# Attention scores in strips of 32 rows, and head outputs with tokens on partitions, in a fused audio block

### Which function is being tuned?

```python
h = tok(x)                       # (64, 62, 256): tanh(pair @ Wd.T + bd) @ Wp.T + bp, layernorm
n = layernorm(h)
latent = (n @ Wk + n @ Wv) @ W_down_kv          # 64 columns
qh, kh, vh = heads(n @ Wq), heads(latent @ W_up_k), heads(latent @ W_up_v)
scores = clip(einsum('bhqd,bhkd->bhqk', qh, kh) / 16, -1e4, 1e4) * decay[q, k]
attn = softmax(clip(scores, -1e4, 1e4))
h = h + einsum('bhqk,bhkd->bhqd', attn, vh).reshape(B, S, D) @ Wo
h = h + gated_experts(layernorm(h))             # relu(x @ W1 + b1) @ W2 + b2, 4 experts
```

### What was edited?

The array is split in four strips of 32 rows for the scores instead of two of 64: one product now makes two heads (62 keys each, 124 columns) instead of four, there are 16 products a tile instead of 8, and they go to four PSUM banks. The mask has two columns instead of four, so the keys are expanded in two copies. The head outputs are made with tokens on partitions: the turned probabilities are the weights (64 columns) and the values move (32 columns), 16 products a tile as before. VectorE scales them there by the inverted sums, two turns put their columns on partitions, ScalarE rounds the high part from PSUM and VectorE subtracts it for the low part. Spreading, turning and copying the inverted sums is gone, and GpSimd's low part too. Some PSUM banks change places, the second norm's turn stands behind the first expert product in all steps, and the projection stands later in the steps 9 to 29.

```diff
-HPQ = 4
+ROW_TILES, HPT = 4, 2
...
 def y_bank(t):
-    return 5 if t >= 2 * FAST else 7 if t % 2 and t < 8 else 0
+    return 3 if t >= 2 * FAST else 7 if t in (1, 3, 5) else 1 if t == 2 * FAST - 1 else 0
...
 def h_bank(gi):
-    return 5 if gi >= KF * FAST or gi % 2 == 0 else 1
+    return 3 if gi >= KF * FAST or gi % 2 == 0 else 1
...
-    return (0, 5)[i % 2] if i <= LINEAR else (0, 5, 6)[(i - LINEAR) % 3]
+    return (0, 3)[i % 2] if i <= LINEAR else (0, 5, 6)[(i - LINEAR) % 3]
...
+        sc_cols = slice(D, D + KD * HPT * S)
+        ps_sc = [psum[:, b, sc_cols].rearrange("p (m c) -> p m c", m=KD) for b in range(4, 8)]
+        ps_sc_h = psum[:, 4:8, sc_cols].rearrange("p b (h k) -> p b h k", k=S)
+        ps_pT = psum[:, 4:6, :]
...
+        ps_heads = psum[:, 7, 0:D]
...
# GpSimd
-                if tile_in(n5):
-                    pool.wait_ge(oT_hi_ok, n5 + 1)
-                    nc.gpsimd.tensor_tensor(oT_lo[:, :, :], oT[:, :, :], oT_hi[:, :, :].bitcast(F32), ALU.subtract).then_inc(oT_lo_ok, 1)
...
# ScalarE
-                for h in range(HPQ):
+                for h in range(HPT):
                     last = nc.scalar.activation(k_exp[:, :, :, h, :].rearrange("p m b t -> p (m b) t"),
                                                 ps_qk.rearrange("p m (b t) -> p (m b) t", t=S), ACT.Copy, scale=headmask[:, h:h + 1])
...
+            def round_heads(n5):
+                if not tile_in(n5):
+                    return
+                act.wait_ge(heads_turned, n5 + 1)
+                after(act, at_sum, n5)
+                nc.scalar.activation(oT_hi[:, :, :], ps_oT, ACT.Copy).then_inc(oT_hi_ok, 1)
...
-                    act.wait_ge(inv_turned, n5 + 1)
-                    after(act, oT_ok, n5)
-                    nc.scalar.activation(inv_T[:, :, :], ps_inv, ACT.Copy).then_inc(inv_T_ok, 1)
...
-                    for m in range(KD):
-                        last = nc.scalar.activation(
-                            inv_x[:, m, :, :, :], row_inv[:, :].rearrange("p (o m h) -> p m o h", m=KD, o=2)[:, m, :, :].unsqueeze(3).broadcast_to([P, 2, HPQ, DH]),
-                            ACT.Copy)
...
# VectorE
                 dve.wait_ge(pv_sum, n + 1)
-                dve.wait_ge(inv_T_ok, n + 1)
-                after(dve, oT_lo_ok, n)
-                nc.vector.tensor_tensor(oT[:, :, :], ps_oT, inv_T[:, :, :], ALU.mult).then_inc(oT_ok, 1)
+                dve.wait_ge(inv_ok, n + 1)
+                after(dve, heads_turned, n)
+                nc.vector.tensor_tensor(heads[:, :].rearrange("p (h d) -> p h d", d=DH), ps_heads.rearrange("p (h d) -> p h d", d=DH),
+                                        row_inv[:, :].unsqueeze(2).broadcast_to([P, HEADS, DH]), ALU.mult).then_inc(heads_ok, 1)
+
+            def heads_lo(n):
+                if not tile_in(n):
+                    return
+                dve.wait_ge(oT_hi_ok, n + 1)
+                nc.vector.tensor_tensor(oT_lo[:, :, :], ps_oT, oT_hi[:, :, :].bitcast(F32), ALU.subtract).then_inc(oT_lo_ok, 1)
...
# TensorE
+            def turn_heads(n5):
+                if not tile_in(n5):
+                    return
+                pe.wait_ge(heads_ok, n5 + 1)
+                for k in range(KD):
+                    last = nc.tensor.transpose(ps_oT[:, k, :], heads[:, k * P:(k + 1) * P], ident[:, :])
+                last.then_inc(heads_turned, 1)
...
                     after(pe, pT_ok, n5)
+                    after(pe, v_ok, min(n3, TILES))
+                    after(pe, h1_ok, n5)
+                    pe.wait_ge(y_cent, min(2 * (s - 1), 6))
                     for m in range(KD):
-                        for odd in range(2):
-                            for clip in range(2):
-                                rows = slice(HALF * odd, HALF * (odd + 1))
-                                last = nc.tensor.matmul(ps_sc[HALF * clip:HALF * (clip + 1), odd, m, :, :].rearrange("p h k -> p (h k)"),
+                        for clip in range(2):
+                            for r in range(ROW_TILES):
+                                rows = slice(2 * DH * r, 2 * DH * (r + 1))
+                                last = nc.tensor.matmul(ps_sc[r][HALF * clip:HALF * (clip + 1), m, :],
                                                         q_sb[rows, m, 2 * (n4 % 2) + clip, :],
                                                         k_exp[rows, m, 2 * (n4 % 2) + clip, :, :].rearrange("p h k -> p (h k)"), start=True, stop=True)
                     last.then_inc(sc_sum, 1)
-                if tile_in(n6) and s > SPARSE:
-                    turn_second(n6, n3)
...
                 first_layer(ua)
-                if tile_in(n6) and s <= SPARSE:
-                    turn_second(n6, n3)
+                if tile_in(n6):
+                    turn_second(n6, n3, n4)
...
-                    pe.wait_ge(inv_x_ok, n5 + 1)
-                    after(pe, x2_lo_ok, min(n6 + 1, TILES))
-                    after(pe, v_ok, min(n3, TILES))
-                    for m in range(KD):
-                        last = nc.tensor.transpose(ps_inv[:, m, :], inv_x[:, m, :, :, :].rearrange("p o h d -> p (o h d)"), ident[:, :])
-                    last.then_inc(inv_turned, 1)
...
-                    for m in range(KD):
-                        for clip in range(2):
-                            cols = slice(HALF * clip, HALF * (clip + 1))
-                            for j in range(HEADS // 4):
-                                last = nc.tensor.matmul(ps_oT[32 * j:32 * (j + 1), m, cols], v_bd[:, n5 % 2, 4 * m + j, clip, :, :].rearrange("p e d -> p (e d)"),
-                                                        pT[:, 4 * (j // 2) + 2 * m + j % 2, cols], start=True, stop=True)
+                    for j in range(ROW_TILES):
+                        for m in range(KD):
+                            for clip in range(2):
+                                rows, block = slice(HALF * clip, HALF * (clip + 1)), 2 * j + m
+                                last = nc.tensor.matmul(ps_heads[rows, 2 * DH * block:2 * DH * (block + 1)], pT[:, block, rows],
+                                                        v_bd[:, n5 % 2, 4 * m + j, clip, :, :].rearrange("p e d -> p (e d)"), start=True, stop=True)
                     last.then_inc(pv_sum, 1)
...
                 if ramp:
-                    front_end(y1, 0)
+                    front_end(y1, KF * FAST)
+                    turn_heads(n5)
                     hidden(turned[2], 0)
                 else:
                     hidden(turned[1], 0)
                 if dense:
                     second_layer(ua)
+                if not ramp:
+                    turn_heads(n5)
                 front_end(ym, turned[0] + 1 if turned[0] is not None else GROUPS)
                 first_layer(uc)
-                if s >= SPARSE:
+                if dense:
                     project(n5)
                 if not ramp:
                     hidden(turned[2], 0)
                 second_layer(ub if dense else ua)
+                if SPARSE <= s < DENSE:
+                    project(n5)
```

More of the change, by code:

```diff
@@ L202, in build @@
         decay = sb("decay", [P, S], stack=pa)
-        headmask = sb("headmask", [P, HPQ], stack=pa)
+        headmask = sb("headmask", [P, HPT], stack=pa)
         y_stats = sb("y_stats", [P, 6], stack=pa)
@@ L222, in build @@
         q_sb = sb("q_sb", [P, KD, 4, HALF], stack=pa)
-        k_exp = sb("k_exp", [P, KD, 4, HPQ, S], stack=pa)
+        k_exp = sb("k_exp", [P, KD, 4, HPT, S], stack=pa)
         v_bd = sb("v_bd", [P, 2, HEADS // 2, 2, 2, DH], stack=pa)
@@ L229, in build @@
         pT = sb("pT", [P, HEADS // 2, P], stack=pa)
-        inv_x = sb("inv_x", [P, KD, 2, HPQ, DH], stack=pa)
-        inv_T = sb("inv_T", [P, KD, P], stack=pa)
-        oT = sb("oT", [P, KD, P], stack=pa)
+        heads = sb("heads", [P, D], stack=pa)
         oT_hi = sb("oT_hi", [P, KD, P], F32R, pa)
@@ L252, in build @@
         ps_qk = psum[:, 2, 0:KD * PC].rearrange("p (m c) -> p m c", m=KD)
-        ps_sc = psum[:, 3:5, 0:2 * HPQ * S].rearrange("p b (m h k) -> p b m h k", m=KD, k=S)
-        ps_sc_h = psum[:, 3:5, 0:2 * HPQ * S].rearrange("p b (h k) -> p b h k", k=S)
-        ps_pT = psum[:, 3:5, :]
+        sc_cols = slice(D, D + KD * HPT * S)
+        ps_sc = [psum[:, b, sc_cols].rearrange("p (m c) -> p m c", m=KD) for b in range(4, 8)]
+        ps_sc_h = psum[:, 4:8, sc_cols].rearrange("p b (h k) -> p b h k", k=S)
+        ps_pT = psum[:, 4:6, :]
         ps_xT = psum[:, 6, 0:KD * P]
@@ L259, in build @@
         ps_oT = psum[:, 7, 0:KD * P].rearrange("p (m c) -> p m c", m=KD)
-        ps_inv = psum[:, 6, 0:KD * P].rearrange("p (m c) -> p m c", m=KD)
+        ps_heads = psum[:, 7, 0:D]
         ps_at = psum[:, 7, 0:D]
@@ L284, in build @@
         probs_ok, sum_ok, inv_ok, p_turned, pT_ok = (sem(s) for s in ("probs_ok", "sum_ok", "inv_ok", "p_turned", "pT_ok"))
-        inv_x_ok, inv_turned, inv_T_ok = (sem(s) for s in ("inv_x_ok", "inv_turned", "inv_T_ok"))
```

(58 more changed lines are left out.)

### What did one profiled run look like?

One profiled execution on the slowest core, in us unless ns is written; L12 is line 12 of the kernel. 1 busy time (PEld: TensorE's weight loads), 2 busy tenths in 40 slices (PEclk: granted clock), 3 DMA queues, 4 the chain that ended last, 5 costly groups with the idle time before them and its releaser, 6 DMA issues.

```text
span 1101.3 us, 22331 instructions
## 1 busy us (share of the span) xinstructions
PE 1061.3 (96%) x8956; PEld 986.4 (90%) x8956; DVE 640.7 (58%) x1313; ACT 628.0 (57%) x1304; POOL 289.9 (26%) x352
## 2 busy tenths in 40 slices
PE   8988799999999998899999999999999999999997
PEld 8877799999999987798999999999999999999997
DVE  4667777777787787686654323336554654344333
ACT  5656676677777766676754544444444444444443
POOL 4767544444545434532210010100000000000000
PEclk9999999999999999999999999999999999999999
DMA  6111001111100004002111111131111111223111
GB/s 222 56 58 57 19 21 38 38 39 39 38 19 22 20 20 152 20 21 104 31 38 61 52 37 38 63 125 38 37 45 68 37 38 37 57 66 101 57 56 38
DMA packets 29514, 58.50 MB, mean 53 GB/s; under 512 B 3426, under 2 KB 19812, under 8 KB 28388
## 3 DMA queue, kind: packets, MB, share of 16 engines
q1 hardware_dynamic: 29412, 57.09, 16.1%
HBM read 44.89 MB, written 12.19 MB: 52 GB/s over the span
## 4 chain that ended last, share of the span: by engine, by line
PE 78%; DVE 9%; POOL 5%; ACT 3%; issue 3%; DMA 2%; SPq 0%; DVEq 0%; ACTq 0%
PE psum L1078 24%; PE psum L1079 23%; PE psum L1080 23%; PE psum L1224 2%; DVE probs L989 2%; DVE row_max L984 2%; DMA x_raw<-in_xT_dram 2%; DVE fh_lo L853 1%; PE psum L1252 1%; ACT fh_hi L656 1%; PE psum L1290 1%; PE psum L1199 1%; POOL oT_lo L553 1%; ACT psum L650 1%; POOL h_rstd L576 1%
## 5 line engine op out<-in xcount | busy, mean ns | idle before, releaser
L853 DVE TENSOR_TENSOR fh_lo<-psum,fh_hi 128x496 fp32r<-128x496 f32 x256 | 172.5, 674 | 336.1 <-ACT fh_hi L656 336.1
L1078 PE MATMUL psum<-we_hi,fh_hi 128*128 128x256 f32 x1024 | 290.2, 283 | 3.9 <-DVE fh_lo L853 3.5
L1079 PE MATMUL psum<-we_lo,fh_hi 128*128 128x256 f32 x1024 | 289.1, 282 | 0.0
L1080 PE MATMUL psum<-we_hi,fh_lo 128*128 128x256 f32 x1024 | 289.1, 282 | 0.0
L652 ACT ACTIVATE psum<-psum,b1T 128x496 f32<-128x496 f32 x168 | 109.1, 649 | 245.9 <-PE psum L1080 245.9
L1078 PE MATMUL psum<-x_hi,we_hi 128*128 128x248 f32 (+1 forms) x688 | 231.6, 337 | 5.1 <-DVE fh_lo L853 2.9
L1079 PE MATMUL psum<-x_lo,we_hi 128*128 128x248 f32 (+1 forms) x688 | 228.6, 332 | 0.0
L1080 PE MATMUL psum<-x_hi,we_lo 128*128 128x248 f32 (+1 forms) x688 | 228.1, 332 | 0.0
L1078 PEld LDWEIGHTS psum<-we_hi,fh_hi 128*128 128x128 f32 x1024 | 194.6, 190 | 12.7 <-DVE fh_lo L853 4.8
L1079 PEld LDWEIGHTS psum<-we_lo,fh_hi 128*128 128x128 f32 x1024 | 194.5, 190 | 6.0
L1080 PEld LDWEIGHTS psum<-we_hi,fh_lo 128*128 128x128 f32 x1024 | 195.2, 191 | 0.0
(11 more groups left out here) (145 smaller groups left out, 1831.4 us busy)
## 6 DMA issues: line engine op xcount, KB each, us to landing
x_hi<-x_spill SPq DMA_DIRECT2D x21, 496.0 KB, 3.5
x_lo<-x_spill SPq DMA_DIRECT2D x21, 496.0 KB, 4.4
x_raw<-in_xT_dram SPq DMA_DIRECT2D x15, 496.0 KB, 3.4
we_raw<-in_w_dram SPq DMA_DIRECT2D x6, 1024.0 KB, 7.8
x_spill<-x_hi SPq DMA_DIRECT2D x16, 248.0 KB, 2.5
x_spill<-x_lo SPq DMA_DIRECT2D x16, 248.0 KB, 2.7
out_dram<-resid SPq DMA_DIRECT2D x16, 192.0 KB
resid<-in_w_dram SPq DMA_DIRECT2D x2, 1024.0 KB, 6.1
```

Source lines behind the costliest of these rows:

```text
L853: nc.vector.tensor_tensor(fh_lo[:, i % SLOTS, :, 0:S], ps_f_clips(i), fh_hi[:, i % SLOTS, :, 0:S].bitcast(F32), ALU.subtract).then_inc(f_l ...
L1078: nc.tensor.matmul(dst, lhs_hi, rhs_hi, start=first, stop=False)
L1079: nc.tensor.matmul(dst, lhs_hi, rhs_lo, start=False, stop=False)
L1080: return nc.tensor.matmul(dst, lhs_lo, rhs_hi, start=False, stop=last)
```

### How long did it take before?

| | before |
|---|---|
| median of 3 (lowest to highest) | 1103.03 us (1102.62 to 1104.24) |
| the profiled execution's time / its span | 1103.21 us / 1101.3 us |
| busy, whole span: TensorE, VectorE, ScalarE, GpSimd | 1061.3, 640.7, 628.0, 289.9 us |
| TensorE busy, 0 to 50, 50 to 100, 100 to 150 us | 45.15, 43.23, 42.55 us |
| TensorE busy, each 50 us from 150 to 400 | 49.51, 49.76, 49.51, 49.76, 49.52 us |
| TensorE busy, 400 to 450, 450 to 500 us | 42.84, 47.40 us |
| TensorE busy, 600 to 1101 us | 494.93 of 501 us |
| granted clock of TensorE | 0.993 of 2.4 GHz |

### What was expected?

The prediction took TensorE, busy over 99% between 150 and 400 us, as the bound. Scores, head outputs, projection waits, the new turn's wait and the first steps summed as -12 + 8 - 7 + 4 + 2 = -5 us: 1098 us, range 1083 to 1112.

### Did it help?

New time over old: 1.0133, so slower.

| | before | after |
|---|---|---|
| median (lowest to highest) | 1102.84 us (1102.62 to 1104.24) | 1117.11 us (1115.09 to 1120.71) |
| ratio, 95% interval | | 1.0133 [1.0114, 1.0152]: slower by 14.3 us |
| the profiled execution's time / its span | 1103.21 / 1101.3 us | 1117.31 / 1115.4 us |

The account below looks back on a forecast made before the run.

Parts of the forecast that it names:

- Scores 1.07 to 0.70 us a tile, 12 us gained.: TensorE's scores: strips of 32 rows run eight products side by side instead of four, 0.70 us a tile, 12 us gained.
- TensorE is busy over 99% between 150 and 400 us, so its own time counts one to one.: Attention blocks: TensorE's own time counts in full; ScalarE's and GpSimd's time counts only where TensorE now waits for it.
- Head outputs 0.91 us a tile, 8 us lost.: TensorE's head outputs: same columns streamed but every load twice as wide, 0.66 to 0.91 us a tile, 8 us lost.
- 7 us of waits for the projection's low part gone.: Projection: of 11.0 us waiting for GpSimd's low part, 7 us go as that moves to VectorE and the projection later.
- 2 us had been set for that: First steps: the longer chain, with the low part queued behind the normalisation, costs 2 us.
- A wait of 4 us at the new turn, 0.25 us in half of the steps.: New turn, behind product, scaling and only one or two short products: a 0.25 us wait in half the steps, 4 us.
- The strongest other case, 1117 us, scores gain nothing and head outputs double.: Attention blocks: loads bound narrow products, head outputs +21 us, less 7 us of waits, about 1117 us; slower overall 0.30.

### Why was the prediction wrong?

It forecast 1098 us, 5 us faster, and the kernel took 1117.11 us, 14.3 us slower.

**Main cause.** The second part of the change, the head outputs with tokens on partitions and the longer chain behind them (product, scaling by VectorE, turn, rounding by ScalarE, subtraction by VectorE, projection), costs 14.3 us on top of the scores in strips: the kernel with the strips alone took 1102.85 us, with both parts 1117.11 us. Without the strips the second part alone took 1130.38 us, 27 us more than before.

Some 10 of the 14 us arose in the steady steps, the stretch in which every pair of steps looks the same, and there the loss can be followed. Two steps took 31.67 us before and 31.08 us with the strips alone. With the strips and the old head outputs issued twice, which adds 0.44 us a tile as against the 0.47 us of the new form, they took 31.56 us: 0.48 us more for product time, net of a wait of some 0.35 us for GpSimd that it filled. With the whole change and VectorE's gate weights moved out of the way they took 32.02 us: 0.46 us more, most of it around the new turn, whose weight load waits for VectorE's scaling (4.3 us between 150 and 380 us); no run tried that wait by itself. With the change as it stands they took 32.87 us: 0.85 us more, which is the largest piece. It is the wait of the first expert product in every odd step for `fh_lo`, the low part of the experts' hidden layer that VectorE subtracts; it came to 19.0 us on the whole span against 6.4 us before.

Of these only the `fh_lo` wait was undone by itself: with nothing but the gate weights moved in VectorE's queue the `fh_lo` wait vanished from the steady steps, and the time fell from 1117.11 to 1113.28 us, while the turn's wait for VectorE's scaling rose from 3.6 to 9.4 us. On the whole time the old outputs issued twice cost 3.7 us (1106.50 us). How the other 7 us, from there to 1113.28 us, divide between the new turn, the projection's low part in the first 150 us (7.3 us of waits, 1.8 us before) and the granted clock stays open.

Point by point:

- *Scores 1.07 to 0.70 us a tile, 12 us gained.* The size was right (0.68 us, 12.5 us over 32 tiles), the credit was not: with the strips alone the time stayed at 1102.85 us against 1103.15 us. Steps 10 to 26 of the program gave 4.8 us, and the steps 26 to 35, where the projection waits for GpSimd, took 4.8 us back. With the new head outputs in place and the projection early, the strips were worth 10 us (1130.38 without, 1120.31 us with them): the same saving is worth nothing or most of its size, by the chain that ends next.
- *TensorE is busy over 99% between 150 and 400 us, so its own time counts one to one.* This is the step that failed. The statement came from one stretch and was applied to all 32 tiles, and even in that stretch other chains end close behind: issuing the old head outputs twice, 0.44 us a tile, made two steps 0.48 us longer, not 0.9. And a TensorE that is busy leaves no room for a chain to become later, which the sum did not price (below).
- *Head outputs 0.91 us a tile, 8 us lost.* Mis-sized: 1.13 us, 15 us. How much of it the time felt depends on the waits at hand: 3.7 us where the old products, issued twice, could fill a wait; without the strips, in steady steps with no wait listed, the head outputs' own 0.95 us made up most of the 1.13 us by which two steps grew.
- *7 us of waits for the projection's low part gone.* They went from 11.0 to 7.9 us. In the steady steps the wait did disappear, as forecast, but in the first steps, where the low part stands in VectorE's queue behind the normalisation, it rose from 1.8 to 7.3 us; 2 us had been set for that.
- *A wait of 4 us at the new turn, 0.25 us in half of the steps.* The sum, 3.6 us, came out right by luck, as the place was another: between 150 and 380 us no product of the turn waits, only its weight load does, 0.3 us in every second step (2.1 us), and the 3.6 us lie before and after.
- *Not in the sum at all, and the largest loss in the steady steps:* that VectorE, which waits in order for the projection before it normalises, makes the gates and subtracts `fh_lo`, was made later by the very move that was to remove the projection's wait. The trace of before showed how near it was: that subtraction ended 0.68 us before the product that needs it (264.90 + 0.67 against 266.25 us). Counted from the odd step's scores, `fh_lo` came 1.1 us later, and TensorE reached that product 0.6 us sooner.
- *The strongest other case, 1117 us, scores gain nothing and head outputs double.* It hit the time by luck, by other means than it named: the scores' products did get shorter, the head outputs grew 1.7 times, and the waits grew on the whole where it took 7 us off.

With the projection put back early, the `fh_lo` wait in the steady steps went as well, yet the kernel took 1120.31 us. There the steps 26 to 35 grew from 149.9 to 157.7 us, with waits of up to 2.08 us for the projection's low part. In these two kernels, then, the place of the projection chose which of the two waits was paid; it did not shorten the chain.

### What carries over to other kernels?

An engine that is busy 99% of a stretch does not make its own time worth one to one: before crediting a saving or a cost, read how far behind it the next chain ends, in each stage by itself, since a stage with waits can take back what a full one gives. When work is moved later to spare one wait, follow the in-order queue of the engine that waits for it, down to the last instruction behind it that another engine needs. To price product time apart from the chain around it, issue the old products twice, and read which waits the second set filled, since the price is net of these.

### What did the runs show of the hardware?

Two forms with the same count of products and loads took different times. Weight loads of the changed kernel and of the kernel before, 150 to 400 us (the first two 15 tiles, the last 16):

```profile
L1294 PEld LDWEIGHTS psum<-v_bd,pT 128*64 128x64 f32 x480 | 15.2, 138 | 2.0
...
L1236 PEld LDWEIGHTS psum<-k_exp,q_sb 32*64 32x64 f32 x480 | 6.7, 131 | 1.9
```

```profile
L1290 PEld LDWEIGHTS psum<-pT,v_bd 128*32 128x32 f32 x512 | 7.9, 109 | 2.1
```

32 loads of 64 columns kept the load path busy for 15.2 / 15 = 1.01 us a tile with 128 rows each, and for 6.7 / 15 = 0.45 us where they went to four strips of 32 rows; 32 loads of 32 columns with 128 rows took 7.9 / 16 = 0.49 us. The mean load took 131 ns in the strips and 138 ns in the new head outputs, so the strips' loads overlapped more, and in the new head outputs loads fill nearly the whole 1.13 us. The products' own records did not get shorter either: 224 ns with 32 moving columns, 222 ns with 64. The Trainium skill, "TensorEngine Tiling (Array Packing)", Performance Considerations, states that a product has a fixed overhead, so that one with a single moving column takes as long as one with 60, and advises against taking the tiling from a dimension that is already small; these two records are in line with it, though 64 columns lie just above that and the two forms differ in the width of their weights too. Whether loads or the short products set the 1.13 us was not tried.

After long waits of TensorE the granted clock fell to its lower level (1.2 instead of 2.4 GHz) for a part of the next stretch. In the first steps of the changed kernel TensorE was busy only 6.19 of the 10 us from 90 to 100 us, and 100 to 110 us has a mean of 0.74; before, the same stretches have 1.00.

```profile
90.00:100.00 10.00, 6.19 (x71) 5.65 (x71) 8.92 (x15) 5.12 (x12) 5.23 (x7) 0.92 0.00 0
100.00:110.00 10.00, 10.00 (x93) 9.46 (x93) 4.77 (x11) 3.93 (x9) 5.74 (x6) 0.74 0.17 53
```

The columns are those of the table by stretch: busy time of PE, PEld, DVE, ACT and POOL with instructions, the granted clock, the share of the DMA engines and GB/s.
